# The tail of an eight-core layer kernel reordered, and its loads from the mixer's end on put in another order

### What is the reference?

```python
x = hidden_states                                  # (4, 512, 512) f32
xn = layernorm(x)
s = mamba_mixer(xn, in_proj_w, conv_weight, ...)   # 64 heads of 64, 8 groups, state 128
g = silu(nf4_ffn(xn, w1, w2, w3))                  # weights through NF4 by blocks of 64; 1376 wide
x = x + s * g                                      # first residual
xn = layernorm(x)
# attention of one kv head, over the 16 features of each row
q = einsum("bsD,Ddh->bsdh", xn, Wq) + bq           # 16 x 32 heads; only the sum over heads matters
k, v = xn @ Wk + bk, xn @ Wv + bv                  # 16 each
p = softmax(einsum("bsdh,bse->bsde", q, k) / 4)
s = broadcast(einsum("bsde,bse->bsd", p, v), heads)
# 16 experts, 56 wide, top 2 by a softmax over logits
w = top2(softmax(xn @ gate_w.T))                   # renormalised, by (row, expert)
h = silu(xn @ g.T) * (xn @ u.T)                    # 896 wide
g = silu(einsum("bei,hei,be->bh", h, d, w))
x = x + s * g                                      # second residual
```

### What does the change do?

SyncE loads tile 5 of the quantised network ahead of the wait for the mixer's end, expert tile 1 behind tile 6, and then network tiles 7 and 8 ahead of expert tiles 2 and 3, as far as the list shows. The silu of the network's sum starts on the first half of the rows when that half's last matmul is done (a semaphore of its own, half_down), and the second half waits for the whole; the same at the end of the experts. Both halves' products with the mixer's output are on VectorE, where the second was on GpSimd, and stand between the steps of the other half. GpSimd makes the last expert tile's low parts ahead of the residual, where they stood behind it. The attention scores (product on GpSimd, maxima on VectorE, Exp on ScalarE, sums on VectorE) come behind the choice of experts; the Exp stands behind the second expert tile's high part.

```diff
--- before.py
+++ after.py
@@ -640,7 +640,7 @@
         ge_ok, sg_ok, x1_ok, stats, mean_var, var_eps, rstd_ok, normed = (
             t_sem(n) for n in ("ge_ok", "sg_ok", "x1_ok", "stats", "mean_var", "var_eps", "rstd_ok", "normed"))
         x_turned, x_hi, x_lo, p_mm, part_ok, proj_ok, wsplit = (t_sem(n) for n in ("x_turned", "x_hi", "x_lo", "p_mm", "part_ok", "proj_ok", "wsplit"))
-        qk_ok, qk_less, sg_last = t_sem("qk_ok"), t_sem("qk_less"), t_sem("sg_last")
+        qk_ok, qk_less, half_down, scored = (t_sem(n) for n in ("qk_ok", "qk_less", "half_down", "scored"))
         seq, less_max, expd, t_summed, result, routed, wts_ok, rep_ok, w_done, o_ok, stored = (
             t_sem(n) for n in ("seq", "less_max", "expd", "summed", "result", "routed", "wts_ok", "rep_ok", "w_done", "o_ok", "stored"))
         def order(f):
@@ -785,11 +785,10 @@
             load_last_down(0)
             load_next(3)
             load_next(4)
+            load_next(5)
             stored_pieces(PIECES)
             sp.wait_ge(add_done, OT * GROUPS)
             load_expert(0)
-            load_expert(1)
-            load_next(5)
             sp.dma_start(wq[:].rearrange("p k d h -> p k (d h)"), ins["wq"]).then_inc(head_ld, 16)
             sp.dma_start(bq.rearrange("p d h -> p (d h)"), ins["bq"].partition_broadcast(P)).then_inc(head_ld, 16)
             sp.dma_start(wraw[:, :, QK:], ins["wkvr"]).then_inc(head_ld, 16)
@@ -797,12 +796,18 @@
                 sp.dma_start(bias[:, QK * (j + 1):QK * (j + 2)], ins[b].partition_broadcast(P)).then_inc(head_ld, 16)
             sp.dma_start(desc[:], ins["desc"]).then_inc(head_ld, 16)
             load_next(6)
+            load_expert(1)
+            load_next(7)
             load_expert(2)
+            load_next(8)
             sp.dma_start(rep_raw, ins["rep"]).then_inc(kept.const_ld, 16)
             sp.dma_start(xi[:], ins["x"][SEQ - OWN:, :].rearrange("(a p) d -> p a d", p=P)).then_inc(masks_ld, 16)
-            for f in range(7, NF):
-                load_next(f)
-                load_expert(f - 4)
+            load_expert(3)
+            load_next(9)
+            load_expert(4)
+            load_next(10)
+            load_expert(5)
+            load_expert(6)
             for c in range(OT):
                 sp.wait_ge(x1_ok, OT + c + 1)
                 sp.dma_start(out_dram[c * P:(c + 1) * P, :], xi[:, c, :]).then_inc(stored, 16)
@@ -919,20 +924,17 @@
             for t in range(NF):
                 if 1 <= t <= FOLDS:
                     sum_heads(t)
-                if 0 <= t - EX_FROM < MT - 1:
+                if 0 <= t - EX_FROM < MT:
                     low_expert(t - EX_FROM)
-            pool.wait_ge(ge_ok, OT)
-            pool.tensor_tensor(ge[:, OT - 1, :], ge[:, OT - 1, :], kept.sacc[:, OT - 1, :], ALU.mult).then_inc(sg_last, 1)
             for c in range(OT):
                 pool.wait_ge(mean_var, c + 1)
                 pool.tensor_scalar(t_ve[:, c:c + 1], mv[:, c, 1:2], EPS, 1.0, ALU.add, ALU.mult).then_inc(var_eps, 1)
                 pool.wait_ge(var_eps, c + 1)
                 pool.tensor_tensor(rstd[:, c:c + 1], t_ve[:, c:c + 1], t_half[:], ALU.pow).then_inc(rstd_ok, 1)
-            low_expert(MT - 1)
-            pool.wait_ge(proj_ok, OT)
+            pool.wait_ge(result, 1)
             pool.tensor_tensor(sc[:], pair(qq), along(kk), ALU.mult).then_inc(qk_ok, 1)
             pool.wait_ge(qk_ok, 1)
-            pool.wait_ge(seq, 6)
+            pool.wait_ge(scored, 5)
             pool.tensor_tensor(sc[:], sc[:], pair(mx[:]), ALU.subtract).then_inc(qk_less, 1)
 
         @block.vector
@@ -1106,14 +1108,13 @@
                 dve.wait_ge(kept.const_ld, 64)
                 dve.tensor_copy(rep[:], rep_raw).then_inc(rep_ok, 1)
 
+            def gate_sum(c):
+                dve.wait_ge(ge_ok, c + 1)
+                dve.tensor_tensor(ge[:, c, :], ge[:, c, :], kept.sacc[:, c, :], ALU.mult).then_inc(sg_ok, 1)
+
             def first_residual(c):
                 dve.wait_ge(masks_ld, 32)
-                if c < OT - 1:
-                    dve.wait_ge(ge_ok, c + 1)
-                    dve.tensor_tensor(ge[:, c, :], ge[:, c, :], kept.sacc[:, c, :], ALU.mult).then_inc(sg_ok, 1)
-                    dve.wait_ge(sg_ok, c + 1)
-                else:
-                    dve.wait_ge(sg_last, 1)
+                dve.wait_ge(sg_ok, c + 1)
                 dve.tensor_tensor(x1[:, c, :], ge[:, c, :], xi[:, c, :], ALU.add).then_inc(x1_ok, 1)
 
             def row_stats(c):
@@ -1160,35 +1161,35 @@
 
             def scores():
 
-                dve.tensor_reduce(kmax[:], kk, AX_X, ALU.max).then_inc(seq, 1)
-                dve.tensor_reduce(kmin[:], kk, AX_X, ALU.min).then_inc(seq, 1)
-                dve.wait_ge(seq, 3)
-                dve.tensor_tensor(mx[:], qq, per_tile(kmax[:]), ALU.mult).then_inc(seq, 1)
-                dve.tensor_tensor(m2[:], qq, per_tile(kmin[:]), ALU.mult).then_inc(seq, 1)
-                dve.wait_ge(seq, 5)
-                dve.tensor_tensor(mx[:], mx[:], m2[:], ALU.max).then_inc(seq, 1)
+                dve.tensor_reduce(kmax[:], kk, AX_X, ALU.max).then_inc(scored, 1)
+                dve.tensor_reduce(kmin[:], kk, AX_X, ALU.min).then_inc(scored, 1)
+                dve.wait_ge(scored, 2)
+                dve.tensor_tensor(mx[:], qq, per_tile(kmax[:]), ALU.mult).then_inc(scored, 1)
+                dve.tensor_tensor(m2[:], qq, per_tile(kmin[:]), ALU.mult).then_inc(scored, 1)
+                dve.wait_ge(scored, 4)
+                dve.tensor_tensor(mx[:], mx[:], m2[:], ALU.max).then_inc(scored, 1)
 
             def choose():
 
                 dve.wait_ge(expd, 1)
                 dve.tensor_reduce(top[:], pr[:], AX_X, ALU.add).then_inc(seq, 1)
-                dve.wait_ge(seq, 7)
+                dve.wait_ge(seq, 2)
                 dve.reciprocal(top[:], top[:]).then_inc(seq, 1)
-                dve.wait_ge(seq, 8)
+                dve.wait_ge(seq, 3)
                 dve.tensor_tensor(pr[:], pr[:], per_tile(top[:]), ALU.mult).then_inc(seq, 1)
-                mark_top(9, pr, t_one)
-                dve.wait_ge(seq, 14)
+                mark_top(4, pr, t_one)
+                dve.wait_ge(seq, 9)
                 dve.scalar_tensor_tensor(out=p2[:], in0=t_one[:], scalar=-4.0, in1=pr[:], op0=ALU.mult, op1=ALU.add).then_inc(seq, 1)
-                mark_top(15, p2, eq)
-                dve.wait_ge(seq, 20)
+                mark_top(10, p2, eq)
+                dve.wait_ge(seq, 15)
                 dve.tensor_tensor(t_one[:], t_one[:], eq[:], ALU.add).then_inc(seq, 1)
-                dve.wait_ge(seq, 21)
+                dve.wait_ge(seq, 16)
                 dve.tensor_tensor(pr[:], pr[:], t_one[:], ALU.mult).then_inc(seq, 1)
-                dve.wait_ge(seq, 22)
+                dve.wait_ge(seq, 17)
                 dve.tensor_reduce(top[:], pr[:], AX_X, ALU.add).then_inc(seq, 1)
-                dve.wait_ge(seq, 23)
+                dve.wait_ge(seq, 18)
                 dve.reciprocal(top[:], top[:]).then_inc(seq, 1)
-                dve.wait_ge(seq, 24)
+                dve.wait_ge(seq, 19)
                 dve.tensor_tensor(pr[:], pr[:], per_tile(top[:]), ALU.mult).then_inc(result, 1)
 
             def routing():
@@ -1215,7 +1216,7 @@
                 dve.wait_ge(ge_ok, OT + c + 1)
                 dve.wait_ge(o_ok, 1)
                 dve.tensor_tensor(g3, g3, so[:, c, :].rearrange("p (d o) -> p d o", o=1).to_broadcast([P, QK, DM // QK]), ALU.mult).then_inc(sg_ok, 1)
-                dve.wait_ge(sg_ok, OT + c)
+                dve.wait_ge(sg_ok, OT + c + 1)
                 dve.tensor_tensor(xi[:, c, :], ge[:, c, :], x1[:, c, :], ALU.add).then_inc(x1_ok, 1)
 
             def scale_late():
@@ -1373,9 +1374,12 @@
                 low(f)
                 low_weight(third_of, f + 1)
             split_head_weights()
-            for c in range(OT):
-                first_residual(c)
-                row_stats(c)
+            gate_sum(0)
+            first_residual(0)
+            gate_sum(1)
+            row_stats(0)
+            first_residual(1)
+            row_stats(1)
             for c in range(OT):
                 normalise(c)
             for c in range(OT):
@@ -1383,15 +1387,15 @@
             for c in range(OT):
                 t_projected(c)
             logits()
+            choose()
             scores()
-            choose()
             routing()
             hidden(NF)
             for n in range(NF, ALL):
                 low(n)
                 if n + 1 < ALL:
                     hidden(n + 1)
-                if n == NF + 1:
+                if n == NF + 3:
                     attend()
             for c in range(OT):
                 second_residual(c)
@@ -1518,10 +1522,12 @@
                 act.activation(ht[0:w, n % 2, 0, :], act_h[0:w, n % RINGH, :], ACT.Copy).then_inc(hi_ok, 1)
 
             def silu_sums(i):
-                act.wait_ge(d_done, (NF, ALL)[i])
+                act.wait_ge(half_down, i + 1)
```

(9 more changed lines are left out.)

### What does the profiler show before the change?

How to read it: one execution, slowest core, us unless ns; L and a number is a source line. 1 busy time by engine, 2 the same in 40 slices (tenths; PEclk the granted TensorE clock), 3 DMA queues, 4 the chain that set the end, 5 groups by cost and what they waited for, 6 DMA issues and landing times.

```text
span 554.9 us, 6875 instructions; the slowest of 8 cores (536.6 to 554.9 us)
## 1 busy us (share of the span) xinstructions
PE 491.3 (89%) x2192; PEld 324.8 (59%) x2192; DVE 440.4 (79%) x587; ACT 380.3 (69%) x545; POOL 232.6 (42%) x168
## 2 busy tenths in 40 slices
PE   4992997998998999999999899988978996985895
PEld 3541455654744754664574465547656795975884
DVE  3696899998999979979978996999987842746543
ACT  2489587967874987789598588879997663651211
POOL 2200346524753724653380365148336105965000
PEclk9997798999989899989989998999888997995899
DMA  6926693995877594896679559749947399900001
GB/s 165 308 101 167 153 206 89 172 223 123 248 200 133 168 267 137 182 232 218 123 203 224 172 142 273 191 95 207 302 138 172 134 263 263 316 0 1 1 2 38
DMA packets 35779, 93.65 MB, mean 169 GB/s; under 512 B 5648, under 2 KB 11408, under 8 KB 34336
## 3 DMA queue, kind: packets, MB, share of 16 engines
q1 hardware_dynamic: 28976, 61.92, 42.5%
q0 software_dynamic: 4608, 16.12, 15.6%
q10 hardware_dynamic: 2160, 15.17, 7.0%
HBM read 68.36 MB, written 8.72 MB: 139 GB/s over the span
## 4 chain that ended last, share of the span: by engine, by line
PE 45%; DVE 25%; issue 10%; DMA 9%; ACT 5%; SPq 4%; POOL 1%; DVEq 0%; ACTq 0%; POOLq 0%
PE m_p_in L1717 22%; DVE m_cv L951 7%; DVE q_acc L304 5%; PE m_p_ou L1717 5%; PE m_p_bg L61 3%; DMA m_dn<-in_dn 3%; PE m_p_turn L61 2%; DMA q_acc<-q_left 2%; DVE q_max L259 2%; DMA k_raw<-dq_rows 2%; PE m_p_st L1903 2%; PE m_p_in L61 2%; PE m_p_turn L1748 2%; PE m_p_ou L1903 2%; DMA m_dab<-dat 2%
## 5 line engine op out<-in xcount | busy, mean ns | idle before, releaser
L1717 PE MATMUL m_p_in<-m_xn,m_w 128*128 128x512 f32 (+2 forms) x640 | 237.9, 525 | 10.9 <-DVE m_cv L951 10.1
L1717 PEld LDWEIGHTS m_p_in<-m_xn,m_w 128*128 128x128 f32 x640 | 126.6, 205 | 96.5 <-issue 86.2
L287 ACT ACTIVATE q_left<-q_count 128x1024 f32<-128x1024 int8 (+2 forms) x112 | 111.8, 1016 | 7.4 <-DMA q_acc<-q_left 6.3
L280 ACT ACTIVATE q_count<-q_w 128x1024 int8<-128x1024 f32 (+2 forms) x112 | 112.0, 1012 | 0.0
L951 DVE SCALAR_TENSOR_TENSOR m_cv<-m_p_in,m_cp,m_cv 128x511 f32<-128x511 f32 (+2 forms) x144 | 98.3, 699 | 15.2 <-ACT m_cv L1408 14.0
L1408 ACT ACTIVATE m_cv<-m_p_in,m_cp 128x512 f32<-128x512 f32 (+1 forms) x48 | 35.4, 738 | 58.6 <-PE m_p_in L1717 57.0
L304 DVE TENSOR_TENSOR q_acc<-q_acc,q_left 128x1024 f32<-128x1024 f32 (+2 forms) x48 | 60.9, 1295 | 0.0
L272 POOL TENSOR_TENSOR q_w<-q_w,q_inv 128x2048 f32<-128x2048 f32 (+2 forms) x8 | 30.3, 3793 | 59.6 <-DVE q_inv L266 59.6
L310 POOL DMA_DIRECT2D q_acc<-q_left x32 | 28.1, 890 | 64.2 <-DVE q_acc L304 29.7
L1717 PE MATMUL m_p_ou<-m_ow,m_y 128*128 128x512 f32 x112 | 50.4, 593 | 0.1
L318 POOL TENSOR_TENSOR q_acc<-q_acc,q_unit 128x1024 f32<-128x1024 f32 (+2 forms) x16 | 37.4, 2346 | 14.4 <-DMA q_acc<-q_left 14.4
(11 more groups left out here) (224 smaller groups left out, 804.8 us busy)
## 6 DMA issues: line engine op xcount, KB each, us to landing
m_w<-in_w SPq DMA_DIRECT2D x40, 512.0 KB, 9.9
q_acc<-q_left POOLq DMA_DIRECT2D x20, 512.0 KB, 5.0
m_dab<-dat SPq DMA_DIRECT2D x16, 512.0 KB, 12.7
m_ow<-in_ow SPq DMA_DIRECT2D x14, 512.0 KB, 11.4
q_w<-in_w ACTq DMA_DIRECT2D x5, 1024.0 KB, 9.9
dq_rows<-q_acc ACTq DMA_DIRECT2D x5, 1024.0 KB, 6.3
k_raw<-dq_rows SPq DMA_DIRECT2D x20, 256.0 KB, 8.9
m_exc<-exc SPq DMA_DIRECT2D x32, 128.0 KB, 10.7
```

Source lines behind the costliest of these rows:

```text
L280: act.activation(self.slot(self.count, m, self.counts), self.half(self.w, m), ACT.Relu, bias=offset, scale=slope).then_inc(self.counted, 1)
L287: act.activation(self.slot(self.left, m, self.ring), self.slot(self.count, m, self.counts), ACT.Relu, bias=self.both[self.pair(m)], scale= ...
L1717: last = pe.matmul(out, stat(k), mov(k), start=(k == 0), stop=(k == KD - 1))
```

### How fast was the old version?

| | us |
|---|---|
| time, median of 3 runs | 558.61 (558.26 to 559.03) |
| profiled execution | 556.7 |
| span of its slowest core (core 2) | 554.9 |
| spans of all cores | 536.6 to 554.9 |
| TensorE busy in the span | 491.3 (89%) |
| VectorE busy | 440.4 (79%) |
| ScalarE busy | 380.3 (69%) |
| GpSimd busy | 232.6 (42%) |

### What did the forecast say?

TensorE was taken to set the slowest core's pace except where inputs are late. Loads -5, residual -2 and end -0.8 summed to about -8 us, giving 550.5 us, range 546.5 to 556.0.

### What happened to the run time?

Faster: a run takes 0.75% less time than it did.

| | before | after |
|---|---|---|
| time, median of 4 runs, us | 558.82 (558.26 to 559.86) | 553.44 (552.66 to 554.50) |
| ratio, 95% interval | | 0.9925 [0.9899, 0.9951] |
| spans of the cores in the profiled execution, us | 536.6 to 554.9 | 541.7 to 551.2 |
| core 2: first down matmul of the network, us | 436.3 | 433.9 |
| core 2: from there to its last down matmul | 61.7 | 62.1 |

The kernel became faster. The ratio comes to 4.2 us of 558.82; the medians differ by 5.4. The stretches are read from TensorE's timeline of each core in one profiled execution. In the stretch of the network, where the load order acts, nothing was won: it is 1.2 us longer. Behind it 2.1 us were won. On core 2 another 2.4 us lie ahead of the first down matmul, where the change alters nothing; on the mean of the cores nothing was won there.

The account below looks back on a forecast made before the run.

Parts of the forecast that it names:

- The wait of 5.31 us for the raw weights of network tile 6 goes, and the loads bring 5 us net: Network stretch: most of TensorE's 5.31 us wait goes; a new expert-tile wait gives back 2 to 3; net about -5 us.
- the strongest way to the other side: Expert tiles late two or three times, TensorE standing 4 us each, clock falling; ends near 561 us; slower by over 0.2%: 0.08.
- Part of the low clock goes with the wait: After TensorE's wait: part of the low clock goes (granted 0.77 over 15 us, up to 3.4 us of full-speed work lost).
- The DMA engines are the limit a while longer: Network stretch: DMA, 0.97 busy, stays the limit a little longer; a new expert-tile wait gives back some 2 to 3 us.
- The residual, net 2 us: Between the networks: residual's sum about -1, second normalisation about -0.9, chain starting 0.86 us earlier, partly offset; net about -2.
- The choice of experts counts for nothing: The choice of experts gets shorter, but TensorE has other matmuls until about then; nothing counted.
- The end, 0.8 us: At the kernel's end: the last half's chain starts one group of 0.86 us earlier, -0.8 us.
- The Exp and its table loads fit into idle time of ScalarE: Attention scores: the Exp with its table changes falls into idle time of ScalarE; no term in the sum.

### Why the prediction held in time and missed in its largest step

The measured time, 553.44 us, is 5.4 us under before, where 8 us were forecast (550.5, range 546.5 to 556.0). The main cause of the gain that the runs show is the tail, that is, all that was reordered behind the network's matmuls: silu by halves, both halves' products on VectorE, the last expert tile's low parts ahead of the residual, the scores behind the choice of experts. From the last matmul of the quantised network to the end the mean of the cores fell from 56.9 to 54.7 us. With the tail changed alone the ratio to before was 0.9929 [0.9890, 0.9969], while the load order alone gave 0.9992 [0.9956, 1.0028].

That the time lies in the range is in part luck. The 2.1 us that the traces show behind the network would give 556.7 us, outside it, and the largest term of the sum, 5 us for the loads, measured nothing.

- *The wait of 5.31 us for the raw weights of network tile 6 goes, and the loads bring 5 us net.* This is the step that failed, by its size: the loads brought nothing. The wait did go, and TensorE then stood 4.68 us on the same core for another reason. Expert tile 1, now behind tile 6 in SyncE's list, came later than ScalarE wanted it; ScalarE waited 6.40 us, and silu and the high parts of the network's weights stood behind that in its queue. The network's stretch was 60.6 us before and 61.8 after; on another chip it was 60.0 with the old order and 60.3 with the new. The prediction named this wait and put its cost at 2 to 3 us; it cost the whole gain. What it gave as the strongest way to the other side, TensorE standing 4 us behind ScalarE's wait, is what happened, once on each core (2.8 to 4.8 us) and not two or three times.
- *Part of the low clock goes with the wait.* It stayed: in the 15 us from 460 us on the granted clock was 0.77 before and after on the core that was the slowest before, since one idle time took the other's place. With ScalarE's expert parts put behind the tile's own silu and splits, no wait behind the split was longer than 0.6 us and none for raw weights longer than 1.9, the granted clock in the 15 us that begin 20 us behind the first down matmul was 0.96 on the mean of the cores instead of 0.88, and the network's stretch fell from 61.3 to 57.5 us, with the loads in their new order both times. So a gain of 3.8 us could be had there, and it was the order of ScalarE's queue that kept it back. How much of it needs the new order of loads is open, as ScalarE's new order was not run with the old one.
- *The DMA engines are the limit a while longer.* They were 0.97 busy in that stage before, 0.98 after, and 1.00 on a core of the kernel with ScalarE's queue reordered, where TensorE had no gap. They were full, but there the bytes came in time; what mattered was which instruction stood in front of which. On one core of that kernel TensorE still stood 1.25 and 1.86 us for raw weights.
- *The residual, net 2 us.* The trace gives 1.15 us up to the first transpose and 0.50 to the experts' first matmul, 1.65 together. The named lines did as forecast: 1.63 to 0.69 us for the residual's sum, and 1.48 to 0.55 for the second normalisation.
- *The choice of experts counts for nothing.* So it was on the mean: from the experts' first matmul to their first down matmul 13.11 us before, 13.10 after, with single cores from 12.2 to 13.7.
- *The end, 0.8 us.* Measured 0.66 (5.86 to 5.20 us from the last matmul to the end).
- *The Exp and its table loads fit into idle time of ScalarE.* No wait of TensorE came from them.

The prediction did not see that the two parts hang together. GpSimd makes the last expert tile's low parts ahead of the residual now; that is free only where GpSimd is through by then. With the load order of before it was not: VectorE's two splits of the projection weights took 1.37 and 1.38 us beside GpSimd's instructions, against 0.28 and 0.42 alone, and the mean from the network's last matmul to the first transpose was 5.94 us instead of 4.91. The new loads made the room: GpSimd's work ahead of the experts waits for the attention weights, and on one core these came 22.5 us behind the first down matmul instead of 26.0, while the network's stretch ended later. Where the reordering of ScalarE shortened that stretch, the room was gone again, and the splits took 1.37 and 1.38 us. The Trainium skill, "SBUF — State Buffer", section "SBUF: two separate sides", says that GpSimd and VectorE share one pair of ports: where VectorE runs in a two-port mode or has two inputs in SBUF, whichever of the two starts first holds the pair for its whole instruction, and the other blocks meanwhile. The trace agrees for the second split, which has two inputs in SBUF: 0.42 us alone, 1.38 beside GpSimd's instructions, which take some 1.36 each (24.40 us for 18). The first split, a cast of 0.28 us alone, took 1.37 in the same place; no run shows in which mode it ran.

What stays open: the medians differ by 5.4 us, and the traces account for 2.1 us behind the network, of which the network's stretch takes 1.2 back. The mean span of the eight cores fell by 0.6 us only in the profiled executions (547.6 to 547.0), and by 0.5 on another chip, where the ratio of the times, side by side, was 0.9973 [0.9919, 1.0028]. So most of the 5.4 us is not a gain of the mean core. The time is that of the slowest of eight cores, and these reach the network's first down matmul, ahead of which nothing was changed, at 422.5 to 436.3 us before and 424.6 to 433.9 after. Whether the change has a part in that narrower spread was not settled. Nor is all of the 1.2 us a matter of the loads: in the first 12 us of the network's stretch the granted clock was 0.96 before and 0.90 after on the mean of the cores, ahead of the waits told here, which is some 0.7 us by an estimate from these two figures. Why the clock was lower there is open; in the five profiled executions on the other two chips it was 0.97 or more.

### What carries over to other kernels?

A transfer that is moved behind another is not free because its data are used later: look in which engine's queue its first reader stands, and what stands behind that reader. Put a reader that may have to wait for DMA behind the work that the critical engine waits for; here that was worth 3.8 us of the network's stretch with the loads in their new order, where the new order of loads alone was worth nothing. And before work of GpSimd is moved ahead of a chain on VectorE, see from the timeline that GpSimd is done by then. Where the time is that of the slowest of eight cores, set the difference of the times beside the stretches' means over the cores before a part of the change is credited with it: here the times differ by 5.4 us and the mean spans by 0.6.

### What did the runs show that was not expected?

The idle time of TensorE was nearly the same size with either cause (5.31 and 4.68 us on one core), and the lower clock came with it in the same way: 0.77 granted on that core in the 15 us from 460 us on, which begin in the gap, and 1.00 on a core that had no such gap. And a short VectorE cast, 0.28 us alone, can take 1.37 us beside GpSimd, five times as long; such a line is worth looking for in any stretch in which both engines are busy.
